# Two attention layers on 16 x 16 images: the keys' bias by the vector engine, earlier statistics, x's low part on GpSimd

### Which function is being tuned?

```python
def layer0(x, w_qkv, w_out):               # along columns (0) and along rows (1), summed
    q, k, v = split(x @ w_qkv)              # 16 heads of 16 channels
    return ((q @ k.T) * 256 ** -0.5) @ v @ w_out      # no softmax

def layer1(x, Wq, bq, Wk, bk, Wv, bv, Wo, bo, sigma):
    q, k, v = x @ Wq.T + bq, x @ Wk.T + bk, x @ Wv.T + bv
    out = sum(softmax(q @ k.T - dist / (2 * sigma ** 2)) @ v for rows, columns)
    return out @ Wo.T + bo

x = x + layer0(group_norm(x), ...)
x = x + layer1(group_norm(x), ...)
```

### Which lines change?

bk's load moves to the later group of small loads, and TensorE's first group variance waits for Wq and Wk alone. bk is spread over a tile by VectorE (`bk_rep`) and multiplied with Wq on TensorE beside the fold of bq; the column r is then taken from the diagonal, as c1 was. G fills one bank of 512 columns and is read in one instruction by ScalarE and by VectorE. Batch 1's statistics come ahead of the second key-value product, on ScalarE its normalisation comes ahead of the mask, and two masks of the softmax change places on VectorE. The subtraction for `xn_lo` moves from VectorE to GpSimd, in front of `xt_lo`. GpSimd's sum of x1 and the bias moves one batch later, behind the turn; `out_ready` gets an initial count so that it stays a positive wait.

```diff
 sync:
-    sp.wait_ge(out_ready, b + 1)
+    sp.wait_ge(out_ready, b + 2)
...
-    sp.dma_start(wk_in[:, :, DIM], bk...).then_inc(qk_loaded, 16)     # behind w_qkv, ahead of wo
...
+    sp.dma_start(wk_in[:, :, DIM], bk...).then_inc(bias_loaded, 16)   # behind bq and bv
 gpsimd, turn(b):
     pool.wait_ge(xn_hi_done[0], b)
+    pool.tensor_tensor(xn_lo[0][:, :, :], xn[0][:, :, :], xn_hi[0][:, :, :].bitcast(FP32), ALU.subtract).then_inc(xn_split[0], 1)
 gpsimd, batch(b, has_prev):
     turn(b + 1)
     if has_prev:
+        add_bias(b - 1)
         weights(b - 1)
+    else:
+        pool.wait_ge(bias_step, 5)
     inverse_root(b + 2, BOTH)
+def add_bias(b):
     pool.wait_ge(x1_ready, b + 1)
-    pool.wait_ge(out_ready, b)
-    if not has_prev:
-        pool.wait_ge(bias_step, 5)
+    pool.wait_ge(out_ready, b + 1)
     for t in range(TT):
         last = pool.tensor_tensor(x1b[:, t, :], x1[:, t, :], bias_out[:, :], ALU.add)
     last.then_inc(x1b_ready, 1)
 scalar:
-    for c in range(CC):
-        last = act.activation(g_hi[:, c, :], g_bank[c][:, 0:DIM], ACT.Copy)
-    last.then_inc(fold_hi_done, 1)
+    act.activation(g_hi[:, :, :].rearrange("p c n -> p (c n)"), fold_bank[:, :], ACT.Copy).then_inc(fold_hi_done, 1)
...
+    normalise(0, 1)
     mask_kv(0)
-    normalise(0, 1)
 vector:
+    dve.memset(y_out[:, 0, 0:P], 0.0).then_inc(out_ready, 1)
 vector, split_x(b):
     dve.tensor_copy(xn_hi[0][:, :, :], xn[0][:, :, :]).then_inc(xn_hi_done[0], 1)
-    dve.wait_ge(xn_hi_done[0], b)
-    dve.tensor_tensor(xn_lo[0][:, :, :], xn[0][:, :, :], xn_hi[0][:, :, :].bitcast(FP32), ALU.subtract).then_inc(xn_split[0], 1)
 vector, low_g():
-    for c in range(CC):
-        dve.tensor_copy(r_col[:, c:c + 1], g_bank[c][:, DIM:DIM + 1])
-        last = dve.tensor_tensor(g_lo[:, c, :], g_bank[c][:, 0:DIM], g_hi[:, c, :].bitcast(FP32), ALU.subtract)
-    last.then_inc(fold_split, 1)
+    dve.tensor_tensor(g_lo[...], fold_bank[:, :], g_hi[...].bitcast(FP32), ALU.subtract).then_inc(fold_split, 1)
 vector, take_columns():
+    const(dve.tensor_tensor(scratch[:, :, 0:P], fold_bank[:, DIM:2 * DIM]..., ident..., ALU.mult))
+    dve.tensor_reduce(r_col[:, :], scratch[:, :, 0:P], AX.X, ALU.add).then_inc(bias_step, 1)
 vector, ahead of the loop:
     for c in range(CC):
+        dve.tensor_scalar(bk_rep[:, c, :], scratch[:, 0, 0:P], wk_in[:, c, DIM:DIM + 1], None, ALU.mult)
...
+    make_mask(1)
     statistics(1, ONLY_X, moments_of(0, 1))
     spread(1, ONLY_X)
-    mask_kv(0)
     variance(1, ONLY_X)
     coefficients(1, ONLY_X)
-    make_mask(1)
+    mask_kv(0)
     split_x(1)
 tensor, fold_columns():
+    pe.wait_ge(wot_done, 1)
...
+    for e in range(CC):
+        pe.matmul(fold_bank[:, DIM:2 * DIM], bk_rep[:, e, :], wl1[:, 0, e, :], start=(e == 0), stop=(e == CC - 1))
 tensor, fold_g(m, e):
-    pe.matmul(g_bank[m][:, 0:DIM + 1], wl1[:, 0, e, m * P:(m + 1) * P], wk_in[:, e, :], ...)
+    pe.matmul(fold_bank[:, m * DIM:(m + 1) * DIM], wl1[:, 0, e, m * P:(m + 1) * P], wk_in[:, e, 0:DIM], ...)
 tensor, ahead of the loop:
     keep_busy(1)
-    pe.wait_ge(qk_loaded, 3 * 16)
+    pe.wait_ge(qk_loaded, 2 * 16)
     group_variance(0, ONLY_X)
...
     fold_columns()
+    group_variance(1, ONLY_X)
     key_value(0, 0)
-    group_variance(1, ONLY_X)
```

More of the change, by code:

```diff
@@ L66, in build @@
         bq_rep = sb("bq_rep", [P, CC, P])
+        bk_rep = sb("bk_rep", [P, CC, P])
         bv2_rep = sb("bv2_rep", [P, CC, P])
@@ L142, in build @@
         t_bank, vp_banks, s_bank, at_bank, pv_bank = bank[1], [bank[0], bank[6]], bank[7], bank[7], bank[7]
-        fold_bank, g_bank, column_bank = bank[7], [bank[7], bank[4]], bank[6]
+        fold_bank, column_bank = bank[7], bank[6]
         last_x_bank, last_t_bank, last_vp_banks = [bank[6], bank[3]], [bank[0], bank[2]], [bank[6], bank[7]]
@@ L227, in _ @@
                 sp.dma_start(wqkv_in[:, axis, 0, :], w[0:P, :]).then_inc(w_loaded[axis], 16)
-            sp.dma_start(wk_in[:, :, DIM], bk.rearrange("(c p) -> p c", p=P), allow_slow_non_contiguous=True).then_inc(qk_loaded, 16)
             sp.dma_start(wl1[:, 2, :, :], wo.rearrange("(c p) n -> p c n", p=P)).then_inc(l1_loaded, 16)
@@ L231, in _ @@
                 sp.dma_start(bias_in[:, i, :], vector.rearrange("(c p) -> p c", p=P), allow_slow_non_contiguous=True).then_inc(bias_loaded, 16)
+            sp.dma_start(wk_in[:, :, DIM], bk.rearrange("(c p) -> p c", p=P), allow_slow_non_contiguous=True).then_inc(bias_loaded, 16)
             sp.dma_start(sig[:, :], sigma.rearrange("(a n) -> a n", a=1).partition_broadcast(P)).then_inc(bias_loaded, 16)
@@ L351, in _ @@
                 batch(b, True)
+            add_bias(LAST - 1)
             pool.wait_ge(x1_ready, BATCHES)
@@ L764, in low_g @@
                 dve.wait_ge(fold_hi_done, 1)
-                for c in range(CC):
-                    dve.tensor_copy(r_col[:, c:c + 1], g_bank[c][:, DIM:DIM + 1])
-                    last = dve.tensor_tensor(g_lo[:, c, :], g_bank[c][:, 0:DIM], g_hi[:, c, :].bitcast(FP32), ALU.subtract)
-                last.then_inc(fold_split, 1)
+                dve.tensor_tensor(g_lo[:, :, :].rearrange("p c n -> p (c n)"), fold_bank[:, :],
+                                  g_hi[:, :, :].rearrange("p c n -> p (c n)").bitcast(FP32), ALU.subtract).then_inc(fold_split, 1)
             def take_wo():
@@ L780, in take_columns @@
                                         ident[:, :].unsqueeze(1).broadcast_to([P, CC, P]), ALU.mult))
-                dve.tensor_reduce(c1[:, :], scratch[:, :, 0:P], AX.X, ALU.add).then_inc(bias_step, 1)
+                const(dve.tensor_reduce(c1[:, :], scratch[:, :, 0:P], AX.X, ALU.add))
+                const(dve.tensor_tensor(scratch[:, :, 0:P], fold_bank[:, DIM:2 * DIM].rearrange("p (c n) -> p c n", c=CC),
+                                        ident[:, :].unsqueeze(1).broadcast_to([P, CC, P]), ALU.mult))
+                dve.tensor_reduce(r_col[:, :], scratch[:, :, 0:P], AX.X, ALU.add).then_inc(bias_step, 1)
                 dve.tensor_tensor(bias_out[:, :], fold_bank[:, 0:DIM], bo_row[:, :], ALU.add).then_inc(bias_step, 1)
@@ L822, in _ @@
             low_g()
-            dve.wait_ge(bias_loaded, 4 * 16)
+            dve.wait_ge(bias_loaded, 5 * 16)
             dve.memset(scratch[:, 0, 0:P], 1.0).then_inc(bias_step, 1)
@@ L1192, in fold_g @@
             def fold_g(m, e):
-                return pe.matmul(g_bank[m][:, 0:DIM + 1], wl1[:, 0, e, m * P:(m + 1) * P], wk_in[:, e, :],
+                return pe.matmul(fold_bank[:, m * DIM:(m + 1) * DIM], wl1[:, 0, e, m * P:(m + 1) * P], wk_in[:, e, 0:DIM],
                                  start=(e == 0), stop=(e == CC - 1))
```

### Where does the old version spend its time?

One profiled execution on the slowest core, in us unless ns is written; L12 is line 12 of the kernel. 1 busy time (PEld: TensorE's weight loads), 2 busy tenths in 40 slices (PEclk: granted clock), 3 DMA queues, 4 the chain that ended last, 5 costly groups with the idle time before them and its releaser, 6 DMA issues.

```text
span 234.0 us, 7886 instructions
## 1 busy us (share of the span) xinstructions
PE 211.2 (90%) x3194; PEld 184.9 (79%) x3194; DVE 164.2 (70%) x447; ACT 111.4 (48%) x260; POOL 68.2 (29%) x96
## 2 busy tenths in 40 slices
PE   7199967899899999999999999999999999969984
PEld 7165745788788988898889888997899799958872
DVE  5187449756984599459945994599458946786673
ACT  2064243517373656366545745484539362923441
POOL 6040016004604153414441354126411732012100
PEclk9769999999999999999999999999999999999999
DMA  6962300023002410231023202230123112110002
GB/s 204 334 157 43 65 31 3 20 51 115 4 14 51 119 48 4 51 103 67 0 50 71 103 0 45 50 117 12 39 51 99 35 35 52 49 50 0 0 0 90
DMA packets 16397, 14.22 MB, mean 61 GB/s; under 512 B 3712, under 2 KB 15872, under 8 KB 16384
## 3 DMA queue, kind: packets, MB, share of 16 engines
q1 hardware_dynamic: 15120, 12.40, 20.2%
q10 hardware_dynamic: 1264, 1.64, 2.2%
HBM read 7.74 MB, written 2.10 MB: 42 GB/s over the span
## 4 chain that ended last, share of the span: by engine, by line
PE 57%; DVE 14%; issue 12%; DMA 5%; POOL 3%; ACT 2%; SPq 2%; ACTq 1%; DVEq 1%; POOLq 0%
PE bank L930 20%; PE tiled L930 12%; PE tiled L994 7%; PE tiled L1017 6%; DVE kv L637 5%; DMA wk_in<-in_L_conv_bk_dram 4%; PE tiled L1034 2%; DVE t_lo L701 2%; DVE x L734 2%; PE bank L937 2%; DMA v_wide<-k_v 1%; PE bank L1179 1%; SPq L246 1%; DVE y_out L691 1%; POOL xt_lo L297 1%
## 5 line engine op out<-in xcount | busy, mean ns | idle before, releaser
L406 ACT ACTIVATE o_hi<-o_turned 128x256 fp32r<-128x256 f32 x30 | 12.9, 523 | 33.0 <-DVE o_turned L645 33.0
L306 POOL TENSOR_TENSOR rstd<-var_eps,minus_half 128x4 f32<-128x4 f32 (+1 forms) x10 | 9.3, 929 | 65.8 <-DVE var_eps L613 65.8
L387 ACT ACTIVATE q<-tiled 128x512 f32<-128x512 f32 x16 | 9.6, 597 | 34.9 <-PE tiled L994 32.6
L394 ACT ACTIVATE kv<-tiled,head_scale 128x512 f32<-128x512 f32 x32 | 19.4, 694 | 5.3 <-PE tiled L1017 4.8
L333 POOL TENSOR_TENSOR x1b<-x,bias_out 128x256 f32<-128x256 f32 x14 | 12.5, 909 | 32.0 <-DVE y_out L691 32.0
L645 DVE STREAM_TRANSPOSE o_turned<-tiled 128x512 f32<-128x512 f32 x32 | 20.1, 679 | 0.6 <-PE tiled L1034 0.6
L637 DVE TENSOR_TENSOR kv<-tiled,block_mask 128x1024 f32<-128x1024 f32 x16 | 18.8, 1219 | 2.3 <-PE tiled L1017 2.3
L1034 PE MATMUL tiled<-kv,q 64*32 64x128 f32 x1024 | 16.7, 272 | 3.2 <-issue 1.4
L374 ACT ACTIVATE xn<-bank,nbias,rstd 128x256 f32<-128x256 f32 x30 | 14.6, 564 | 8.6 <-DVE nbias L618 8.6
L297 POOL TENSOR_TENSOR xt_lo<-xn,xn_hi 128x256 fp32r<-128x256 f32 x14 | 16.2, 1180 | 7.6 <-DVE xn_hi L622 7.6
L1034 PEld LDWEIGHTS tiled<-kv,q 64*32 64x32 f32 x1024 | 14.3, 105 | 5.0 <-issue 4.1
(11 more groups left out here) (274 smaller groups left out, 652.9 us busy)
## 6 DMA issues: line engine op xcount, KB each, us to landing
v_wide<-k_v SPq DMA_DIRECT2D x122, 32.0 KB, 2.0
x_res<-in_x_dram SPq DMA_DIRECT2D x8, 256.0 KB, 3.2
x_in<-in_x_dram SPq DMA_DIRECT2D x8, 256.0 KB, 3.3
out_dram<-y_out SPq DMA_DIRECT2D x7, 256.0 KB, 2.2
wqkv_in<-in_L_conv_w_qkv_dram SPq DMA_DIRECT2D x2, 384.0 KB, 6.5
wqkv_in<-in_L_conv_w_qkv_dram ACTq DMA_DIRECT2D x2, 384.0 KB, 7.6
wout_in<-in_L_conv_w_out_dram SPq DMA_DIRECT2D x8, 64.0 KB, 3.9
wl<-in_L_conv_Wq_dram SPq DMA_DIRECT2D x1, 256.0 KB, 3.5
```

The source lines that it names most:

```text
L394: last = act.activation(kv[:, 1, :, :, :, :, head // 2, own].rearrange("p x t c s e -> p (x t c s) e"), tiled[:, 1, :, :].rearrange("p x n ...
L406: last = act.activation(by_axis(o_hi[:, axis, p, :], axis), flipped(axis, p), ACT.Copy)
```

### What were the times without the change?

| what | before |
|---|---|
| time, median of 3 runs | 236.09 us (235.19 to 236.96) |
| the profiled execution: its time, its span | 236.2 us, 234.0 us |
| busy: TensorE matmul, VectorE | 211.2 us (90%), 164.2 us (70%) |
| busy: ScalarE, GpSimd | 111.4 us (48%), 68.2 us (29%) |
| granted TensorE clock, mean | 0.985 |
| loads of the first layer's weights, median from issue to landing | 6.5 us (SyncE's queue), 7.6 us (ScalarE's) |
| load of bk, from issue to landing | 8.5 us |

### Did it help?

The kernel now needs 3.1% less time.

The changed kernel takes 228.38 us (median of 4 runs, 227.84 to 231.78) where the kernel before took 235.64 us on the same chip: a ratio of 0.9685, with an interval from 0.9611 to 0.9758. One of the four runs (231.78 us) is a slow one and is left out of the ratio.

A forecast was written before the change was run, and what follows sets the result against it. TensorE was taken as the bound, busy for nearly the whole span, so only its waits or slow stretches could give time back. Start 4.9, first batch 1.4 and loop 1.6 sum to 7.9 us, giving 228.2 us, range 226.2 to 230.8.

The forecast's parts named there:

- The mechanism named first: At the kernel's start, TensorE waits for bk's scattered load; without bk the first group variance can start about 4.3 us earlier.
- The start: Up to the first keys and values: they start at about 10.3 us instead of 15.2, a gain of 4.9 us.
- The step that the clock would be granted in full once the long pause was gone: Product of the queries' and keys' weights at the start: 2.4 GHz instead of 1.2, saving up to 1.8 us more.
- another reason: At the start, normalisation and the attention weights' landing, near 10 us, end last and set the first keys and values.
- The first batch: Batch 1's normalisation leaves the masks' shadow, xn_lo's 1.70 us wait goes, transposes come earlier; net 1.4 us with o_lo.
- The step that failed: First batch: queries wait about 0.9 us for ScalarE's mask, now behind the normalisation; counted against the gain.
- The loop: VectorE's 1.11 us for xn_lo leaves the chain ahead of t_lo; TensorE's visible 0.32 us wait goes, 1.6 us in five batches.
- The way in which the time could have risen: GpSimd's xn_lo and the shifted turn hold up the next projection; chance of a slower kernel 0.02.
- the strongest such case: Next projection held up 1.5 us in seven batches, another load replacing bk at the start: about 239 us; slower, chance 0.02.

### Why was the prediction right in its sum and where its steps missed?

The forecast was 228.2 us and the kernel took 228.38. The mechanism named first is the main cause: TensorE waited at the start for bk, 1 KB that landed 8.5 us after its issue, while the matmul behind that wait had its input at about 6.7 us. Without the wait that matmul started at 7.05 us instead of 11.20, and the first keys and values at 10.21 instead of 15.21. With bk's early load and the wait for it put back, useless as they were by then, the changed kernel took 234.51 us, 0.9913 of the time before, against 0.9685 without them. The part on bk alone, in the kernel before, gave 0.9831. The agreement of the sums is better than that of the terms:

- The start, forecast at 4.9 us, gave 5.00 us up to the first keys and values and 4.47 us up to batch 1's first transposes. That the group variance would start 4.3 us earlier was right (4.15). The step that the clock would be granted in full once the long pause was gone was wrong: it was 0.50, of 2.4 GHz, from about 8 us on, with or without the pause, and the fold of the queries' and keys' weights still took about 3 us. The short pauses of 0.69 us ahead of the group mean and 0.60 us ahead of the group variance, which the forecast passed over, were enough. With filling products in them, whose results go unused, the clock stayed at 1.00 and the fold took 1.97 us. Because the fold was slow, its end, and not the normalisation or the loads, set the start of the first keys and values. The forecast had 10.3 us for another reason; that it agrees with 10.21 is luck. The 0.53 us between 5.00 and 4.47 went in the keys and values, since the clock came back only at about 11.3 us: their first eight products took 3.99 us, against 3.47 in the kernel before.
- The first batch, forecast at 1.4 us, gave 0.35. The waits moved as forecast: those of 1.70 us for xn_lo and of 0.53 us for o_lo are gone, and the queries start 0.96 us later behind batch 1's first transposes (9.12 us against 8.16), where the forecast had 0.9. The step that failed: the longer wait for the mask was counted, the clock behind it was not. After TensorE's pause of 2.10 us the clock was 0.50; the queries took 2.73 us instead of 2.02, and from the first to the twelfth product behind them it was 3.57 us instead of 2.64, some 1.6 us in all. With the mask ahead of the normalisation the clock stayed at 1.00 and the queries took 2.02 us. The new way to bk's column was left out of the sum as well. It needs a product with the identity and a reduction on VectorE, 0.92 us ahead of that engine's transposes. With the part on bk alone that stretch took 1.06 us more than before; in the changed kernel TensorE no longer waits for what follows these two instructions, so no cost of theirs shows there.
- The loop, forecast at 1.6 us because the subtraction leaves the chain ahead of t_lo, gave 2.14 us in five turns, with another cause. With the subtraction put back on VectorE a turn took 23.56 us, against 23.53 in the changed kernel and 23.97 before: moving GpSimd's sum of x1 and the bias is enough, since xn_lo takes 0.69 us without it and 1.11 us beside it. With the sum put back and the subtraction left on GpSimd a turn took 23.76 us. The forecast read the 1.11 us as the price of the subtraction; 0.42 us of it was the neighbour. It gave the sum's move no term.
- The last turn gave 0.66 us that nobody forecast. In the trace before, TensorE's last queries have a pause of 1.41 us that the profile puts down to nothing; the trace after has none there. It also appears with GpSimd's sum put back (1.30 us) and, at the loop's entry, with filling products at the start (1.74 us), and with the part on bk alone the last turn took 20.24 us, without the pause. So it moves about and cannot be credited to the change. In each of the three traces with a pause a 16 KB load of instructions ends 1.2 to 1.5 us before the pause does; whether that is the cause is not tested.

The misses cancel: the start and the first batch fell 1.5 us short, and the loop and the last turn gave 1.2 us more. The way in which the time could have risen, GpSimd holding up the next projection, did not come about in the changed kernel: xn_lo took 1.28 us there and was done at 128.46 us, well ahead of its use at 130.57. With the sum in front of it, though, GpSimd's turn ended at 133.36 us, just as TensorE came for it. The forecast put the strongest such case, 1.5 us in each of seven batches while another load takes bk's place at the start, at 239 us. That is 228.2 and seven times 1.5: it keeps the 4.9 us of the start, which the case gives up, and should have been about 243.6.

### What carries over to other kernels?

Ask of each early wait which of its operands is the last to land: a tiny scattered load in a group with large ones can hold up everything, and here what needed it could be made later. Count what the detour costs on the engine that does it, for it may stand ahead of that stage's own critical work. Where a change makes TensorE wait longer, price the products behind that wait at the lower clock too: here 0.8 us more of waiting went with some 1.6 us of slower products. When an instruction looks long, see what ran beside it before moving it, since moving the neighbour may be enough.

### What did the runs show of the hardware?

- VectorE's subtraction with two operands in SBUF took 1.11 us when GpSimd's sum had started 0.23 us ahead of it, and 0.69 us when GpSimd's xt_lo started 0.11 us behind it; then GpSimd took longer, 2.65 us instead of 2.20. The Trainium skill, "SBUF — State Buffer", section "Who interferes with whom", says that a VectorE instruction with two SBUF inputs contends with a GpSimd instruction that reads SBUF and that the order of issue decides which of the two blocks. The traces here agree.
- TensorE's clock fell from 1.00 to 0.50 at about 8 us after pauses of only 0.69 and 0.60 us in a stretch with few products, and again at about 31.8 us after a pause of 2.10 us, with some 1 us of work between; after pauses of 1.29 and 1.70 us in the first batch of the kernel before it stayed at 1.00. After the 1.9 us wait of the last turn it stayed at 1.00 in the changed kernel and fell with the first batch's mask ahead of batch 1's normalisation (a mean of 0.55 from 202 to 204 us). It differs between kernels that are the same in that stretch.
- With the part on bk alone the record shows a granted clock of 1.00 throughout, yet the fold's eight matmuls took 3.76 us; with filling products at the start, at 1.00 there as well, they took 1.97 us. That record of the clock and the durations do not go together, so the durations are to be read too.
